# Transposed probabilities in the output banks, one step later, and outputs in one piece

## The diff under test

The transposes of unit u move from step u + 1 to step u + 2, right behind the scores of that step, and from the banks of the scores to those of the outputs (the last unit's stay in `ps_score`). The outputs of a unit become one piece between the tokens and the values. ScalarE's order follows. The second product for the spectrum moves one step forward.

```diff
--- before.py
+++ after.py
@@ -142,7 +142,7 @@
 
 MODE_STEPS = {-4: 0, -2: 1}
 MODE_COPY_STEPS = {-3: 0, -1: 1}
-SPECTRAL_STEPS = {0: 0, 2: 1}
+SPECTRAL_STEPS = {0: 0, 1: 1}
 TREND_STEPS = {1: 0, 2: 1}
 FIRST_WEIGHT_STEPS = {0: (0, 1), 1: (2, 3)}
 COARSE_WEIGHT_STEPS = {5: 0, 6: 1, 7: 2, 8: 3}
@@ -307,6 +307,7 @@
         ps_u, ps_q = ps_pair[:, 0], ps_pair[:, 1]
         low_products = [ps_out[:, 0, 0:PART], ps_out[:, 0, PART:2 * PART]]
 
+        ps_turned = lambda u: ps_out if u < STEPS - 1 else ps_score
         ps_mode = lambda g: ps_score[:, 2 + g % 2]
         ps_spectral = lambda g: ps_out[:, g] if g < HEAD_GROUPS else (ps_q, ps_u)[g % 2]
 
@@ -1093,7 +1094,7 @@
                 act.wait_ge(s_pt, u + 1)
                 size = segment_of(u).columns
                 copy(prob_t[:, u % 2, 0:size].rearrange("p (k upper q) -> p upper k q", upper=2, q=HALF),
-                     ps_score[:, 0:2, 0:size // 2].rearrange("p upper (k q) -> p upper k q", q=HALF)).then_inc(s_ptc, 1)
+                     ps_turned(u)[:, 0:2, 0:size // 2].rearrange("p upper (k q) -> p upper k q", q=HALF)).then_inc(s_ptc, 1)
 
             def copy_attended(u):
 
@@ -1119,19 +1120,17 @@
                 nc.scalar.activation(x_rstd[:, p % 2], x_log[:, :], ACT.Exp, scale=-0.5).then_inc(s_rstd, 1)
 
             def unit_step(n):
+                if segment_of(n - 3):
+                    copy_attended(n - 3)
+                if segment_of(n - 2):
+                    copy_transposed(n - 2)
                 if segment_of(n + 1):
                     copy_queries(n + 1)
                 if pair_at(n, TOKENS) is not None:
                     copy_tokens(pair_at(n, TOKENS))
-                if segment_of(n - 1):
-                    copy_transposed(n - 1)
-                if n == STEPS - 1:
-                    exponentials(n)
-                if segment_of(n - 2):
-                    copy_attended(n - 2)
                 if pair_at(n, SCALE) is not None:
                     deviations(pair_at(n, SCALE))
-                if segment_of(n) and n < STEPS - 1:
+                if segment_of(n):
                     exponentials(n)
                 if n in FIRST_WEIGHT_STEPS:
                     for part in FIRST_WEIGHT_STEPS[n]:
@@ -1169,6 +1168,8 @@
                 if n in MODE_COPY_STEPS:
                     copy_mode_dft(MODE_COPY_STEPS[n])
 
+            copy_attended(STEPS - 3)
+            copy_transposed(STEPS - 2)
             copy_transposed(STEPS - 1)
             copy_attended(STEPS - 2)
             copy_mode_dft(HEAD_GROUPS)
@@ -1267,8 +1268,6 @@
                     pe.wait_ge(s_mdftc, HEAD_GROUPS)
                 else:
                     pe.wait_ge(s_sub, 2 * u)
-                if u >= 2:
-                    pe.wait_ge(s_ptc, u - 1)
 
                 for group in range(g.groups):
                     cp, part = divmod(group, g.parts)
@@ -1290,16 +1289,17 @@
 
                 g = segment_of(u)
                 pe.wait_ge(s_exp, u + 1)
-                if u + 1 < STEPS:
-
-                    pe.wait_ge(s_sub, 2 * u + 3)
-                if u >= 1:
-                    pe.wait_ge(s_ptc, u)
+                if u == 0:
+                    pe.wait_ge(s_specc, HEAD_GROUPS)
+                elif u == STEPS - 1:
+                    pe.wait_ge(s_sub, 2 * STEPS)
+                elif u >= 2:
+                    pe.wait_ge(s_scaled, u - 1)
 
                 for k in range(g.columns // PART):
                     for upper in range(2):
                         rows = slice(HALF * upper, HALF * (upper + 1))
-                        last = nc.tensor.transpose(ps_score[:, upper, HALF * k:HALF * (k + 1)], prob[rows, u % 2, PART * k:PART * (k + 1)],
+                        last = nc.tensor.transpose(ps_turned(u)[:, upper, HALF * k:HALF * (k + 1)], prob[rows, u % 2, PART * k:PART * (k + 1)],
                                                    identity[rows, rows])
                 last.then_inc(s_pt, 1)
 
@@ -1331,41 +1331,36 @@
                             last = mm(to, values[keys, p % VALUES, CHUNK * cp + s], prob_t[keys, u % 2, asked], start=True, stop=True)
                 last.then_inc(s_u, 1)
 
-            def outputs(u, bank):
+            def outputs(u):
 
                 g = segment_of(u)
                 pe.wait_ge(s_uc, u + 1)
+
+                pe.wait_ge(s_ptc, min(u + 2, STEPS - 1))
                 if u >= 1:
                     pe.wait_ge(s_scaled, u)
                 else:
-
-                    pe.wait_ge(s_specc, HEAD_GROUPS)
                     pe.wait_ge(s_wfirst, UNITS)
                 if u == SEGMENTS[4].first:
                     pe.wait_ge(s_wlate, UNITS)
                 if u == SEGMENTS[5].first:
                     pe.wait_ge(s_wlate, 2 * UNITS)
-                for head in range(2 * bank, 2 * bank + 2):
+                for head in range(HEADS):
                     last = mm(ps_out[:, head // 2, HEAD_OUT * (head % 2):HEAD_OUT * (head % 2 + 1)], u_t[:, u % 2, PART * head:PART * (head + 1)],
                               w_out[:, g.weights, head], start=True, stop=True)
-                if bank:
-                    last.then_inc(s_out, 1)
+                last.then_inc(s_out, 1)
 
             def unit_step(n):
                 if segment_of(n):
                     scores(n)
+                if segment_of(n - 2):
+                    transposed_weights(n - 2)
                 if segment_of(n + 1):
                     queries(n + 1)
                 if pair_at(n, TOKENS) is not None:
                     transposed_tokens(pair_at(n, TOKENS))
                 if segment_of(n - 3):
-                    outputs(n - 3, 0)
-                if segment_of(n - 3) and n == STEPS - 1:
-                    outputs(n - 3, 1)
-                if segment_of(n - 1):
-                    transposed_weights(n - 1)
-                if segment_of(n - 3) and n < STEPS - 1:
-                    outputs(n - 3, 1)
+                    outputs(n - 3)
                 if segment_of(n - 2):
                     attended(n - 2)
 
@@ -1385,18 +1380,15 @@
                 unit_step(n)
 
 
-            pe.wait_ge(s_sub, 2 * STEPS)
+            transposed_weights(STEPS - 2)
+            transposed_weights(STEPS - 1)
             mode_dft_product(HEAD_GROUPS)
-            transposed_weights(STEPS - 1)
-            outputs(STEPS - 3, 0)
-            outputs(STEPS - 3, 1)
+            outputs(STEPS - 3)
             attended(STEPS - 2)
             mode_dft_product(HEAD_GROUPS + 1)
-            outputs(STEPS - 2, 0)
-            outputs(STEPS - 2, 1)
+            outputs(STEPS - 2)
             attended(STEPS - 1)
-            outputs(STEPS - 1, 0)
-            outputs(STEPS - 1, 1)
+            outputs(STEPS - 1)
 
 
             for g in range(HEAD_GROUPS, GROUPS):
```

## The program it belongs to

```python
for axis in (1, 2):
    X = _layernorm(x, g, b)
    Q, K, V = (X @ w + bias for each)          # heads 4, depth 32
    A = softmax(einsum('bqwnd,bkwnd->bwnqk', Q, K) * scale, axis=-1)
    Y = einsum('bwnqk,bkwnd->bqwnd', A, V)
    x = Y.reshape(B, H, W, HEADS * KD) @ wp + bp
```

## Where the time went without the edit

| | |
|---|---|
| time, median of 3 runs | 287.4 us (286.13 to 288.96) |
| the profiled execution | 287.53 us, span of its slowest core 285.6 us |
| TensorE matmul busy | 259.5 us (91%) |
| TensorE weight load busy | 222.0 us (78%) |
| VectorE busy | 223.5 us (78%) |
| ScalarE busy | 188.4 us (66%) |
| GpSimd busy | 142.5 us (50%) |
| chain that ended last | TensorE 78%, VectorE 7%, ScalarE 3% |

### Its profile

How to read it: one execution, slowest core, us unless ns; L and a number is a source line. 1 busy time by engine, 2 the same in 40 slices (tenths; PEclk the granted TensorE clock), 3 DMA queues, 4 the chain that set the end, 5 groups by cost and what they waited for, 6 DMA issues and landing times.

```text
span 285.6 us, 11490 instructions; the slowest of 8 cores (281.4 to 285.6 us)
## 1 busy us (share of the span) xinstructions
PE 259.5 (91%) x4664; PEld 222.0 (78%) x4664; DVE 223.5 (78%) x424; ACT 188.4 (66%) x358; POOL 142.5 (50%) x230
## 2 busy tenths in 40 slices
PE   0795899999989999999999999999999999998983
PEld 0685777777868787888888788888988888877972
DVE  2899879899888987866578787766687899895662
ACT  1944557779877777656667768775678787857221
POOL 5282443675446344743463445755665656424131
PEclk9999579999999999999999999999999999999989
DMA  6980000351010101011101221222212411131204
GB/s 140 209 149 2 2 2 2 78 100 23 9 21 14 17 15 21 11 19 16 22 13 32 47 49 30 46 43 49 41 43 46 79 34 34 28 75 34 46 21 150
DMA packets 36960, 12.96 MB, mean 45 GB/s; under 512 B 32075, under 2 KB 34635, under 8 KB 36908
## 3 DMA queue, kind: packets, MB, share of 16 engines
q1 hardware_dynamic: 36620, 12.19, 22.0%
q10 hardware_dynamic: 288, 0.03, 0.1%
HBM read 6.71 MB, written 4.19 MB: 38 GB/s over the span
## 4 chain that ended last, share of the span: by engine, by line
PE 78%; DVE 7%; DMA 4%; SPq 4%; issue 3%; ACT 3%; POOL 1%; DVEq 0%; POOLq 0%; ACTq 0%
PE ps_score L1285 18%; PE ps_out L1349 17%; PE ps_pair L1257 17%; PE ps_pair L1331 11%; PE ps_score L1302 10%; PE ps_pair L1241 2%; DMA x_rows<-in_x 2%; SPq L528 2%; PE ps_score L1419 2%; DVE high L718 1%; ACT prob_t L987 1%; ACT prob L1087 1%; DVE row_sums L741 1%; DVE prob L799 1%; DMA x_rows<-fine_out 1%
## 5 line engine op out<-in xcount | busy, mean ns | idle before, releaser
L797 DVE TENSOR_REDUCE row_max<-ps_score 128x8 f32<-128x512 f32 x72 | 49.4, 685 | 20.0 <-PE ps_score L1285 19.9
L1285 PEld LDWEIGHTS ps_score<-z_t,q_t 32*128 32x128 f32 (+1 forms) x1664 | 48.6, 180 | 19.9 <-issue 19.5
L1349 PE MATMUL ps_out<-w_out,u_t 128*128 128x132 f32 x384 | 63.3, 289 | 0.8 <-ACT u_t L987 0.8
L987 ACT ACTIVATE prob_t<-ps_score 128x1024 f32<-128x1024 f32 (+1 forms) x48 | 44.0, 917 | 27.6 <-PE ps_score L1302 27.6
L1285 PE MATMUL ps_score<-z_t,q_t 32*128 32x64 f32 (+2 forms) x1664 | 54.0, 269 | 4.4 <-DVE prob L799 1.6
L1257 PE MATMUL ps_pair<-z_t,w_score 128*128 128x128 f32 x384 | 56.8, 292 | 0.6 <-ACT z_t L1072 0.6
L1349 PEld LDWEIGHTS ps_out<-w_out,u_t 128*128 128x128 f32 x384 | 50.1, 190 | 4.1 <-ACT u_t L987 1.0
L799 DVE TENSOR_TENSOR prob<-ps_score,row_max 128x512 f32<-128x512 f32 x72 | 49.8, 692 | 2.5
L1257 PEld LDWEIGHTS ps_pair<-z_t,w_score 128*128 128x128 f32 x384 | 47.5, 194 | 3.7 <-issue 0.8
L1087 ACT ACTIVATE prob<-prob 128x1024 f32<-128x1024 f32 (+1 forms) x48 | 45.0, 937 | 0.9 <-DVE prob L799 0.8
L987 ACT ACTIVATE u_t<-ps_pair 128x512 f32<-128x512 f32 x48 | 28.7, 597 | 21.1 <-PE ps_pair L1331 21.0
(11 more groups left out here) (107 smaller groups left out, 287.2 us busy)
## 6 DMA issues: line engine op xcount, KB each, us to landing
x_rows<-in_x SPq DMA_DIRECT2D x8, 256.0 KB, 6.9
fine<-out_ring SPq DMA_DIRECT2D x48, 32.0 KB, 2.0
x_in<-fine SPq DMA_DIRECT2D x24, 64.0 KB, 2.6
out<-row_diffs SPq DMA_DIRECT2D x4, 256.0 KB, 3.4
x_rows<-fine_out SPq DMA_DIRECT2D x12, 64.0 KB, 2.2
fine_out<-out_ring SPq DMA_DIRECT2D x44, 16.0 KB, 1.6
coarse_rows<-low SPq DMA_DIRECT2D x4, 128.0 KB, 3.2
x_rows<-high SPq DMA_DIRECT2D x2, 256.0 KB, 5.1
```

What stands on the lines that cost most here:

```text
L797: nc.vector.tensor_reduce(most[:, slots], src[:, slots], AX.X, ALU.max).then_inc(s_max, 1)
L987: copy = lambda out, src, scale=1.0: nc.scalar.activation(out, src, ACT.Copy, scale=scale)
L1285: last = mm(ps_score[rows, s, to:to + g.length], q_t[chans, u % 2, asking], z_t[chans, p % 2, keys], start=True, stop=True)
L1349: last = mm(ps_out[:, head // 2, HEAD_OUT * (head % 2):HEAD_OUT * (head % 2 + 1)], u_t[:, u % 2, PART * head:PART * (head + 1)], w_out[:, ...
```

## Timing with the edit

The kernel now needs 9.0% more time.

The kernel after takes 313.5 us (median of 4, 311.6 to 314.1), the kernel before 287.3 us beside it: 1.090 times as long, 95% interval 1.082 to 1.097. No operation was added. TensorE's busy time went from 259.5 to 262.9 us, its share from 91% to 84%; VectorE's maxima take 49.4 us in both.

What follows compares the result with a forecast made beforehand. TensorE was taken to bound the attention steps. The terms -2.5 - 3.6 + 3.6 + 2.4 + 1.0 gave +0.9 us, so 288.0 us beside 287.4, between 284.0 and 292.5.

Steps and rivals of the forecast that it cites:

- What bounds the kernel: Attention steps: TensorE bounds them, groups back to back at 4.8 us a step, so only waits and switches can change.
- the list of what the change loses: Outputs awaiting ScalarE's copy, 3.6 us in steps without tokens and 2.4 us with them, plus 1.0 us at the end.
- Won: the wait for the next unit's subtraction: Before the transposes, mostly first column stage: 2.5 us won of 4.9 us idle, as they now wait for head scaling.
- Won: one switch less: Outputs in one piece instead of two: about 0.08 us won a step, over 45 steps 3.6 us.
- Lost: the copy that outputs must await: Outputs after ScalarE's copy: 0.3 us lost in 12 fine column steps without tokens, 0.1 us in some 24 with them.
- Lost: the end: Transposes of unit 46 wait for scaling behind unit 44's outputs, with no queries to fill it: 1 us, an estimate.
- The rival on the slow side: Row and column steps: loop of exponentials, attended copy, queries, outputs adds 0.15 us each, to 292 us; no chance given.
- The chances: Whole kernel: faster by over 1% 0.27, within 1% 0.41, slower by over 1% 0.32.

## Afterwards

### Why the prediction was wrong

The main cause of the slowdown: VectorE waits, ahead of the maxima of unit u, for the transposes of unit u - 2, because they read the buffer of probabilities that it is about to overwrite. The change moved those transposes from step u - 1 to step u, right behind the scores, so in the row stage the maxima start 0.82 us behind the scores in place of 0.13. As the transposes themselves now wait for VectorE's head scaling (they share the output banks), the two engines take turns in a closed loop, and TensorE falls from 91% to 84% busy. With a third buffer of probabilities, and all else as changed, the kernel took 294.3 us in place of 313.5; with the wait put behind the first maximum, 294.8 us. About 19 of the 26 us are shown to be this. That it is a loop, and not just a later start of the maxima, is shown by two things. With the third buffer, TensorE's wait for the scaling fell from 13.2 to 3.0 us, though nothing of that wait was changed. And with both waits in place, but the heads scaled ahead of VectorE's sums and mixtures, the kernel took 305.7 us, 8 us less by VectorE's order alone.

Point by point:

- **What bounds the kernel.** That TensorE bounded the attention steps before holds (4.8 us a step, groups back to back). The step that failed is the list of what the change loses. It held ScalarE's copy and the end of the kernel, 7.0 us in all, and left out that VectorE's maxima wait for the transposes. So that wait was put at nothing, and it was worth 19 us. I listed what the *moved* operation waits for and what takes its result, but not who waits for it through `s_pt`, the semaphore that says "your input has been read". This wait was in the printed code, ahead of the first maximum. It was in no row, because before the change it was always met in time.
- **Won: the wait for the next unit's subtraction, 2.5 us.** It vanished as said, and was paid back elsewhere: the idle time before the transposes grew from 4.9 to 14.4 us, since they now waited for the head scaling. I had named that wait, but sized it against VectorE's old timetable. With the third buffer, the idle time before the transposes was 3.9 us, 3.0 of it for the scaling, so that of the 2.5 us 1.0 was won.
- **Won: one switch less, 0.08 us a step.** This term was too small. It was taken from the modelled durations; from start to start, outputs in two pieces held TensorE 1.2 us in a fine step and outputs in one piece 1.0 us, so a switch was worth 0.2 us, and up to 0.4 us in the coarse steps. It was not free, though: with the outputs in one piece and nothing else changed the kernel took 296.1 us, since the copy of the transposed probabilities out of the score banks was left uncovered. In the fine steps there is a gain only with that copy moved to other banks. With the third buffer the steps of the later fine column segment take 4.68 us beside 4.75 before, those of the row stage 4.71 beside 4.81, and the coarse column steps 4.67 beside 4.91. The bank move without the joined outputs was not run.
- **Lost: the copy that outputs must await, 0.3 us without tokens and 0.1 us with them.** This was sized rightly. With the third buffer, outputs start 1.29 us behind the queries in a step without tokens, in place of 1.00, and 0.27 to 0.30 us behind the tokens in the others, in place of 0.22.
- **Lost: the end, 1 us, an estimate.** From the last scores on, the kernel took 32.3 us before, 34.4 us after and 33.8 us with the third buffer: 2.1 and 1.5 us more.
- **The rival on the slow side.** I named a closed loop of exponentials, copy of the attended, queries and outputs and gave it 292 us. It exists: with VectorE's scaling moved ahead of the variances it bounded the row steps, with 5.75 us in an ordinary one, and the kernel took 336.4 us. In the kernel after it is the second path, 6.6 us in the list of waits. But it was priced with maxima that start right behind the scores.
- **The chances.** 0.32 for slower was low for a change that adds two dependencies between engines whose step times (TensorE 4.8 us, VectorE about 4 us of in-order work) leave less than 1 us of slack.

What is left over with the third buffer, 294.3 beside 287.6 us, has other reasons, read from the traces and not tested. Most steps are as fast as before or faster; single ones are much slower: step 10 takes 7.31 us beside 5.51, step 35 8.00 beside 4.93, steps 0 to 3 together 24.0 beside 22.2, and the end 33.8 beside 32.3. The product for the spectrum that the change moves falls into the first steps; it was not put back alone. Step 10 begins with ScalarE's coarse work, which now stands ahead of the copy that queries need. Step 35 has a hole of 1.46 us in the middle of the scores, behind the 34th of their 64 matmuls, for which the profile shows no releaser. All five kernels with the new order have a hole at this same matmul, the two with the old order have none; its cause is open. In both steps TensorE's clock is lower, with a mean of 0.77 in step 10. Windows of the kernel with three buffers, ahead of the hole of step 35, in it, behind it, and after (columns: window, length, busy time of the five engines' tracks, PEclk, DMA share, GB/s):

```profile
187.00:197.00 10.00, 9.92 (x286) 8.25 (x284) 6.27 (x13) 7.27 (x17) 5.22 (x9) 1.00 0.20 43
197.00:199.20 2.20, 0.74 (x47) 0.59 (x38) 1.46 (x4) 0.60 (x1) 1.92 (x4) 1.00 0.22 29
199.20:204.20 5.00, 5.00 (x68) 4.77 (x72) 1.79 (x4) 2.38 (x6) 0.97 (x2) 0.66 0.21 43
204.20:215.00 10.80, 10.62 (x316) 9.70 (x311) 8.57 (x16) 6.33 (x14) 5.80 (x11) 1.00 0.19 39
```

TensorE was 99% busy at the full 2.4 GHz, then 34% busy for 2.2 us, and the 5.0 us behind that ran at a mean of 0.66, that is mostly at the lower of its two levels, 1.2 GHz: the queries took 2.02 us there in place of 1.15. So a hole of 1.46 us cost the step about 3 us. The Trainium skill, in "TensorE: Matmul & The Clock Gate" (Part 1), gives these two levels as the two states of the clock gate, and says that it is set by how busy the engine has been; this trace agrees. The kernel before ran through the same place without a hole and at a clock of 1.00.

### What to carry to other kernels

When an operation moves to a later step, look up every semaphore that it raises and every wait on it, above all waits for "buffer free again": a double buffer that was free a whole step early is free no longer, though no row of the old profile shows the wait. Put such a wait ahead of the operation that writes the buffer, and not at the top of the function: here that one line was worth 19 us. And before joining or moving a piece of work on the engine that bounds, ask what it covers: the second piece of the outputs, which looked like one switch too many, hid 0.67 us of a copy in 34 steps, against the 0.2 us that its switch cost.

### What the runs showed of the hardware

A short hole on TensorE was paid for about twice: behind one of 1.46 us the granted clock averaged 0.66 for 5 us, and the step grew by 3 us. In the other four kernels with the new order, holes of 1.73 to 2.33 us at the same place went with a step that was 3.3 to 5.0 us longer than before. The mean granted clock of the slowest core was 0.978 in the kernel before and 0.952 in the kernel after; the steps with such holes are part of that (0.66 over step 10 and 0.79 over step 35, both 1.00 before). The short waits of the closed loop cost no clock in the row stage: from 218 to 266 us of the kernel after, TensorE was 90% busy and the granted clock stayed at 1.00. TensorE's busy time does not follow the mean clock alone: with the third buffer it was 258.2 us at 0.961, in the kernel before 259.5 us at 0.978.

The releaser in a list of waits is the last one to arrive, not the cause. In the kernel after the longest entry for TensorE was the head scaling, 13.2 us. One wait on VectorE loosened, and it was 3.0 us. What told the two kernels apart was the chain of waits, where VectorE's share went from 7% to 37%, and the gap of about 1 us that VectorE shows ahead of the first maximum in step after step. The Trainium skill, in "Perfetto Trace Analysis" (Optimization Strategy), says that the same gap repeated on an engine that should be saturated can mean too few buffers for the next tile. This case agrees, with a twist: the repeated gap stood on VectorE, which was 72% busy and was not the engine to be saturated, and one more buffer took 19 us off.
